# Second attention: one unrolled pipeline over sequences, row-tiled scores, row sums from a column of ones

## The edit

`cross_stage` is rewritten as one straight program of 51 slots, four to a sequence. In the slots of a sequence b, each engine also does the steps of its neighbours: the gathering, normalising, rounding and projecting of sequence b + 2 or b + 1, and the mixing, second rounding, second projection and moments of sequences b - 1 to b - 3. The whole work on rows is thus done one sequence at a time.

- Scores: four matmuls over 32 rows of the array each (two heads in each 16 + 16 rows) replace one over all 128 rows with 16 heads spread; they write four banks. The keys are spread over 2 heads, with the scale in the mask of pairs.
- Row sums: the values get a 17th column of ones, so the product with the probabilities also gives the sum. ACT no longer accumulates.
- Mask and maximum: one `tensor_tensor_reduce` for each head adds the mask and takes the maximum; a small operation negates the four maxima of a group.
- All copies of the turned probabilities are on ACT. Rounding uses two DVE operations in fp32, with the multiplication in the first of them; ACT's copy takes the rounding constant off.
- POOL issues the fetches of sequences 0 and 1, spreads keys and values, and issues the rest of the fetches before the first deviation.

The core of the diff; in the longer pieces only the new lines and the unchanged lines between them are shown:

```diff
--- before.py
+++ after.py
...
-HPB = P // HD1
-STRIDE = P + HD1
+PAIR = 2
+ROWS = P // GROUPS
+WITH_SUM = HD1 + 1
...
-        qb = [m.sb(f"qb{i}", [P, CB, P]) for i in range(2)]
-        kz = [m.sb(f"kz{i}", [P, H1, P]) for i in range(2)]
-        vz = [m.sb(f"vz{i}", [P, CB, HPB * STRIDE]) for i in range(2)]
-        sm = [m.sb(f"sm{g}", [P, HG, P]) for g in range(GROUPS)]
-        probs = [m.sb(f"d_probs{g}", [P, HG, P]) for g in range(GROUPS)]
-        pT = [m.sb(f"d_pT{g}", [P, HG, P]) for g in range(GROUPS)]
-        negmax, rsum, rinv = (m.sb(n, [P, 2, H1]) for n in ("d_negmax", "d_rsum", "d_rinv"))
+        qT = [m.sb(f"d_qT{i}", [P, CB, P]) for i in range(2)]
+        kz = [m.sb(f"kz{i}", [P, CB, PAIR, P]) for i in range(2)]
+        vs = [m.sb(f"vs{i}", [P, H1, WITH_SUM]) for i in range(2)]
+        sm = [m.sb(f"sm{i}", [P, GROUPS, HG, P]) for i in range(2)]
+        probs = [m.sb(f"d_probs{i}", [P, GROUPS, HG, P]) for i in range(2)]
+        pT = [m.sb(f"d_pT{i}", [P, HG, P]) for i in range(GROUPS)]
+        high, negmax = m.sb("d_high", [P, 2, GROUPS, HG]), m.sb("d_negmax", [P, 2, GROUPS, HG])
+        rinv = m.sb("d_rinv", [P, 2, H1])
...
+        s_bank = [banks[i] for i in (7, 6, 1, 0)]
+        p_bank, o_bank = banks[2:4], banks[4][:, 0:H1 * WITH_SUM].rearrange("p (h d) -> p h d", h=H1)
+        row_bank = (banks[5], banks[7])
+        turned_at = [b[:, 0:C].rearrange("p (c s) -> p c s", c=CB) for b in row_bank]
+        made_at = [b[:, C:2 * C] for b in row_bank]
+        qT_at = banks[5][:, 0:C].rearrange("p (c s) -> p c s", c=CB)
...
+        def has(b):
+            return 0 <= b < B
+        def slots(step):
+            for n in range(-2 * GROUPS, (B + 2) * GROUPS + 3):
+                step(n, n // GROUPS, n % GROUPS)
+        def lagging(do, n):
+            if 0 <= n < GROUPS * B:
+                do(n, n // GROUPS, n % GROUPS)
...
+                def yqT_copy(b, which):
+                    act.wait_ge(turned[which], b + 1)
+                    wait_past(act, made[which], b)
+                    act.activation(yqT[which][:, :, :], turned_at[which], ACT.Identity, bias=unmagic[:, :]).then_inc(yqT_out[which], 1)
+                def q_scale(b):
+                    act.wait_ge(made[0], b + 1)
+                    act.activation(y[:, b, :], made_at[0], ACT.Copy, scale=step_x[:, 0, b:b + 1]).then_inc(q_done, 1)
+                def qT_copy(b):
+                    act.wait_ge(qT_made, b + 1)
+                    wait_past(act, s_made, GROUPS * (b - 1))
                     for c in range(CB):
+                        t = act.activation(qT[b % 2][:, c, :], qT_at[:, c, :], ACT.Identity, bias=bias_col[:, c:c + 1], scale=k.w_step[:, c:c + 1])
+                    t.then_inc(qT_out, 1)
+                def exps(b, g):
+                    act.wait_ge(max_done, GROUPS * b + g + 1)
+                    wait_past(act, pT_made, GROUPS * (b - 2) + g + 1)
                     for h in range(HG):
+                        t = act.activation(probs[b % 2][:, g, h, :], sm[b % 2][:, g, h, :], ACT.Exp, bias=negmax[:, b % 2, g, h:h + 1])
+                    t.then_inc(exp_done, 1)
+                def pT_copy(n, b, g):
+                    act.wait_ge(pT_made, n + 1)
+                    wait_past(act, mixed, n - GROUPS + 1)
+                    act.activation(pT[g][:, :, :], p_bank[n % 2][:, :].rearrange("p (h s) -> p h s", h=HG), ACT.Copy).then_inc(pT_out, 1)
+                def step(n, b, g):
+                    if has(b):
+                        exps(b, g)
+                    if g == 0 and has(b + 1):
+                        q_scale(b + 1)
+                    if g == 1 and has(b - 2):
+                        yqT_copy(b - 2, 1)
+                    if g == 2 and has(b + 1):
+                        qT_copy(b + 1)
+                    if g == 3 and has(b + 2):
+                        yqT_copy(b + 2, 0)
+                    lagging(pT_copy, n - 2)
+                slots(step)
...
+                def turn_y(b, which):
+                    pe.wait_ge(yq_done[which], b + 1)
+                    if which == 0:
+                        wait_past(pe, qT_out, b)
+                    else:
+                        pe.wait_ge(sm_done, GROUPS * min(b + 2, B - 1) + 1)
+                        wait_past(pe, r_scaled, b)
                     for c in range(CB):
+                        t = pe.transpose(turned_at[which][:, c, :], y[:, b, P * c:P * (c + 1)], k.ident[:, :])
+                    t.then_inc(turned[which], 1)
+                def project(b, which):
+                    pe.wait_ge(yqT_out[which], b + 1)
                     for c in range(CB):
+                        t = pe.matmul(made_at[which], yqT[which][:, c, :], k.w_qT[:, which, c, :], start=(c == 0), stop=(c == CB - 1))
+                    t.then_inc(made[which], 1)
+                def turn_q(b):
+                    pe.wait_ge(q_done, b + 1)
+                    for c in range(CB):
+                        t = pe.transpose(qT_at[:, c, :], y[:, b, P * c:P * (c + 1)], k.ident[:, :])
+                    t.then_inc(qT_made, 1)
+                def scores(b):
+                    pe.wait_ge(qT_out, b + 1)
+                    pe.wait_ge(kz_done, b + 1)
+                    wait_past(pe, sm_done, GROUPS * b)
+                    wait_past(pe, r_scaled, b - 2)
+                    for c in range(CB):
+                        for g in range(GROUPS):
+                            i = GROUPS - 1 - g
+                            rows = slice(ROWS * i, ROWS * (i + 1))
+                            t = pe.matmul(s_bank[g][:, PAIR * P * c:PAIR * P * (c + 1)], qT[b % 2][rows, c, :],
+                                          kz[b % 2][rows, c, :, :].rearrange("p h s -> p (h s)"), start=(c == 0), stop=(c == CB - 1),
+                                          skip_group_check=True)
+                            if c == CB - 1:
+                                t.then_inc(s_made, 1)
+                def turn_p(n, b, g):
+                    pe.wait_ge(exp_done, n + 1)
+                    wait_past(pe, pT_out, n - 1)
+                    for h in range(HG):
+                        t = pe.transpose(p_bank[n % 2][:, P * h:P * (h + 1)], probs[b % 2][:, g, h, :], k.ident[:, :])
+                    t.then_inc(pT_made, 1)
+                def mix(n, b, g):
                     if g == 0:
+                        pe.wait_ge(vs_done, b + 1)
+                        wait_past(pe, o_out, b)
+                    pe.wait_ge(pT_out, n + 1)
+                    for i, h in enumerate(heads_of(g)):
+                        t = pe.matmul(o_bank[:, h, :], pT[g][:, i, :], vs[b % 2][:, h, :], start=(g == 0 and i == 0),
+                                      stop=(g == GROUPS - 1 and i == HG - 1), skip_group_check=True)
+                    t.then_inc(mixed, 1)
+                def step(n, b, g):
+                    if g == 0 and has(b):
+                        scores(b)
+                    lagging(turn_p, n - 2)
+                    if g == 0 and has(b + 1):
+                        project(b + 1, 0)
+                    if g == 1:
+                        if has(b + 1):
+                            turn_q(b + 1)
+                        if has(b - 2):
+                            turn_y(b - 2, 1)
+                    if g == 2 and has(b - 2):
+                        project(b - 2, 1)
+                    if g == 3 and has(b + 2):
+                        turn_y(b + 2, 0)
+                    lagging(mix, n - 3)
+                slots(step)
...
+                def keys(b):
+                    wait_past(pool, s_made, GROUPS * (b - 1))
+                    pool.tensor_tensor(kz[b % 2][:, :, :, :], k.keys1[:, :, P * b:P * (b + 1)].unsqueeze(2).to_broadcast([P, CB, PAIR, P]),
+                                       pair_mask[:, :].unsqueeze(1).unsqueeze(3).to_broadcast([P, CB, PAIR, P]), ALU.mult).then_inc(kz_done, 1)
+                def values(b):
+                    wait_past(pool, mixed, GROUPS * (b - 1))
+                    pool.tensor_copy(vs[b % 2][:, :, 0:HD1], k.vals1[:, b, :].rearrange("p (h d) -> p h d", d=HD1)).then_inc(vs_done, 1)
...
+                fetch(0)
+                fetch(1)
+                pool.wait_ge(consts_in, 48)
+                pool.wait_ge(sums_set, 4)
+                keys(0)
+                values(0)
+                fetch(2)
+                keys(1)
+                values(1)
+                for b in range(3, B):
+                    fetch(b)
+                for b in range(2):
+                    spread(b)
+                    add_bias(b)
+                for b in range(B):
+                    if b + 2 < B:
+                        spread(b + 2)
+                        keys(b + 2)
+                        add_bias(b + 2)
+                    if 0 < b < B - 1:
+                        values(b + 1)
+                    if has(b - 2):
+                        add_rows(b - 2)
...
+                def normal(b):
```

(234 more changed lines are left out.)

106 lines of the change are left out of this document (4 added, 102 removed).

## What the kernel has to compute

```python
def _L1_xattn_ref(x, cond, mask, wq, bq, wk, bk, wv, bv, wo, bo):
    ...
    B, N, C = x.shape            # 8, 128, 256
    L = cond.shape[1]            # 128
    H = NUM_HEADS                # 16
    D = C // H                   # 16
    q = _w8a8_linear(x, wq, bq).reshape(B, N, H, D).transpose(0, 2, 1, 3)
    k = (cond @ wk.T + bk).reshape(B, L, H, D).transpose(0, 2, 1, 3)
    v = (cond @ wv.T + bv).reshape(B, L, H, D).transpose(0, 2, 1, 3)
    scores = jnp.einsum('bhnd,bhld->bhnl', q, k) * inv_sqrt_d + mask[:, None]
    attn = jax.nn.softmax(scores, axis=-1)
    o = jnp.einsum('bhnl,bhld->bhnd', attn, v)
    o = o.transpose(0, 2, 1, 3).reshape(B, N, C)
    return _w8a8_linear(o, wo, bo)
```

## Where the time went without the edit

| | us |
|---|---|
| median of 3 runs (932.07 to 932.88) | 932.71 |
| the profiled execution | 931.65 |
| its span in the profile | 929.7 |
| busy in the span: PE, PEld, DVE, ACT, POOL | 753.7, 643.8, 523.8, 387.5, 406.6 |
| busy from 600 to 660 us: PE, DVE, ACT, POOL | 58.2, 48.6, 52.0, 31.3 |

### Its profile

One profiled execution on the slowest core, in us unless ns is written; L12 is line 12 of the kernel. 1 busy time (PEld: TensorE's weight loads), 2 busy tenths in 40 slices (PEclk: granted clock), 3 DMA queues, 4 the chain that ended last, 5 costly groups with the idle time before them and its releaser, 6 DMA issues. The chain is left out here.

```text
span 929.7 us, 14365 instructions
## 1 busy us (share of the span) xinstructions
PE 753.7 (81%) x4487; PEld 643.8 (69%) x4503; DVE 523.8 (56%) x1003; ACT 387.5 (42%) x1058; POOL 406.6 (44%) x342
## 2 busy tenths in 40 slices
PE   5416999999997408999999960599849879999996
PEld 4215788888886407888888850377637668988885
DVE  6985666565654562333333327688764768734344
ACT  6804555555554343333333331588735221122210
POOL 0023844343433284369760008555333237654542
PEclk9858999999999557999999995799958999999999
DMA  8022000000000921779661013000012176233311
GB/s 309 10 99 78 1 2 1 0 0 0 0 0 9 374 98 35 266 257 337 234 249 35 24 32 106 1 1 0 1 36 75 62 183 163 89 93 120 111 31 45
DMA packets 38439, 82.95 MB, mean 89 GB/s; under 512 B 6545, under 2 KB 19217, under 8 KB 38321
## 3 DMA queue, kind: packets, MB, share of 16 engines
q1 hardware_dynamic: 25360, 57.86, 19.4%
q0 software_dynamic: 5856, 17.96, 5.6%
q10 hardware_dynamic: 7168, 6.43, 2.2%
HBM read 75.94 MB, written 9.31 MB: 92 GB/s over the span
## 5 line engine op out<-in xcount | busy, mean ns | idle before, releaser
L85 POOL TENSOR_TENSOR e_h_lo<-e_hid,e_h_hi 128x512 fp32r<-128x512 f32 x48 | 67.3, 1403 | 89.9 <-DVE e_h_hi L2024 88.8
L1812 ACT ACTIVATE e_silu<-e_ring 128x512 f32<-128x512 f32 x48 | 28.7, 598 | 141.2 <-PE e_ring L94 141.2
L1952 DVE TENSOR_TENSOR e_gated<-e_ring,e_silu 128x512 f32<-128x512 f32 x48 | 33.2, 692 | 87.0 <-PE e_ring L94 87.0
L92 PE MATMUL e_ring<-e_yT_hi,e_w_hi 128*128 128x512 f32 x192 | 76.6, 399 | 5.6 <-DVE e_gated L1952 3.4
L689 POOL TENSOR_TENSOR probs_n<-probs,rinv 128x512 f32<-128x512 f32 x32 | 33.3, 1042 | 107.2 <-DVE rinv L757 107.2
L93 PE MATMUL e_ring<-e_yT_lo,e_w_hi 128*128 128x512 f32 x192 | 76.4, 398 | 0.0
L94 PE MATMUL e_ring<-e_yT_hi,e_w_lo 128*128 128x512 f32 x192 | 75.9, 396 | 0.0
L903 POOL TENSOR_TENSOR c_w_lo<-c_w_lo,c_w_hi 128x1024 fp32r<-128x1024 f32 (+2 forms) x36 | 74.9, 2112 | 1.6 <-DMA c_w_hi<-in_pack 1.6
L92 PE MATMUL gu_ps<-c_w_hi,xT_hi 128*128 x184 | 74.1, 403 | 1.1 <-DVE xT_lo L85 1.1
L1246 DVE TENSOR_TENSOR hid<-gu_ps,silu 128x256 f32<-128x256 f32 x92 | 35.8, 389 | 60.2 <-ACT silu L972 60.2
L94 PE MATMUL gu_ps<-c_w_hi,xT_lo 128*128 x184 | 68.4, 372 | 0.0
(11 more groups left out here) (316 smaller groups left out, 2343.4 us busy)
## 6 DMA issues: line engine op xcount, KB each, us to landing
c_w_lo<-in_pack SPq DMA_DIRECT2D x32, 512.0 KB, 6.6
c_w_hi<-in_pack POOLq DMA_DIRECT2D x20, 512.0 KB, 7.3
pack<-in_pack SPq DMA_DIRECT2D x24, 384.0 KB, 3.1
e_share<-c_rows SPq DMA_DIRECT2D x16, 384.0 KB, 5.1
e_share<-c_rows SPq DMA_DIRECT2D x16, 256.0 KB, 5.1
c_w_lo<-in_pack SPq DMA_DIRECT2D x8, 384.0 KB, 9.4
x_slots<-in_zeros SPq DMA_DIRECT2D x1, 2944.0 KB, 11.4
y_slots<-ys ACTq DMA_DIRECT2D x23, 128.0 KB, 3.5
```

Source lines behind the costliest of these rows:

```text
L85: return eng.tensor_tensor(out, x, high.bitcast(fp32), ALU.subtract)
L92: pe.matmul(out, sh, mh, start=first, stop=False, skip_group_check=True)
L1812: act.activation(silu[n % 2][:, :], bank(n, 0)[:, :], ACT.Silu).then_inc(silu_done, 1)
L1952: dve.tensor_tensor(gated[n % EARLY_HALVES][:, :], bank(n, 1)[:, :], silu[n % 2][:, :], ALU.mult).then_inc(gated_done, 1)
```

## Expected

VectorE (DVE) was taken as the limit: eight sequences at 7.9 us (63), front row work 20, back 26, tail 7, in all 116 us, ending the stage 15 us later than before; 948 us predicted, range 926 to 968.

## Measured

The kernel now needs 2.4% more time.

| | before | after |
|---|---|---|
| median, us | 932.80 (932.07 to 933.53) | 957.69 (951.29 to 959.66) |
| span of the profiled execution, us | 929.7 | 955.5 |
| first masked score, us in the span | 598.51 | 589.10 |
| end of VectorE's last operation in the stage, us | 688.46 | 712.56 |

The changed kernel is slower, by a ratio of 1.0242 (95% interval 1.0197 to 1.0288), 24.9 us by the medians. The span grows by 25.8 us and the end of the stage moves by 24.1 us, so nearly all of it lies in this stage.

A forecast was written before the change was run, and what follows sets the result against it.

The forecast's parts named there:

- The direction and the time: Whole kernel: 948 us, range 926 to 968; chances faster 0.27, same 0.07, slower 0.66.
- The start: Ahead of the loop: first deviation behind all sixteen fetches, about 580 us; first masked score at 587.5, a gain of 11 us.
- VectorE as the limit: Whole changed stage: nearly all row work, some 6.6 us a sequence, shares VectorE (DVE) with the masks, making it the limit.
- The mask term: Loop, VectorE: sixteen small operations at 0.3 us plus 0.3 us a group for negation, 6.0 us a sequence against 5.5 before.
- The wait for the scores: Loop: score banks are single and their matmuls wait for VectorE's whole slot, 1.2 us exposed a sequence.
- The conflicts with POOL: Loop: VectorE's conflicts with POOL add 0.7 us a sequence.
- The sum: Stage from first masked score: loop 63 us, front row work 20, back 26, tail 7; 116 us, ending at 703.5.
- the latency of the tail: End of the stage, behind the loop: the tail's latency adds 7 us.

## Afterwards

### Why the prediction was right in direction and range, and where its steps missed

**The main cause.** The change made the kernel 24.9 us slower (932.8 to 957.7 us), and about 16 us of that goes with TensorE's clock. In the new pipeline the products with the probabilities move 17 columns instead of 128, and the granted clock fell to 0.66 of the full one from 589 to 644 us and to 0.50, 1.2 GHz, from 644 to 700 us. The cost shows as VectorE's waits for TensorE: 24.8 us for the scores of the eight sequences and 12.8 us for the products of the last ones. With the products made 136 columns wide again, and nothing else of the pipeline undone, the clock was 0.82 to 0.87, the two waits fell to 19.6 and 4.2 us, and the kernel took 941.6 us, 16.1 us less, although TensorE was given more columns. With half of the products left out they fell to 19.9 and 2.6 us and the kernel took 942.6 us, at a clock of 0.56 to 0.67 up to 680 us and 0.84 behind it. VectorE's own work in the loop was 81 to 82 us in all three kernels, so both gains came from TensorE.

**The cause within the cause.** The narrow product is a part of the cause and not the whole: widened, it gave the clock back, but put alone into the loop before it left the clock at 1.00 and the time unchanged (ratio 0.999, 0.997 to 1.001). The new pipeline also has row-tiled scores, which take less than a third of the time, and waits between its steps. With six unused matmuls ahead of each group of products, and the products still narrow, the clock from 644 us rose from 0.50 to 0.88. The Trainium skill, "TensorE: Matmul & The Clock Gate", Part 1, says that the gate follows how busy the engine has been of late. By the profile's busy time this case does not bear that out: 56.00 us busy of 56.00 at a clock of 0.50. Whether the row tiling or the waits are the other part of the cause was not tried.

**The direction and the time: right.** Forecast were 948 us, 926 to 968, and slower; measured were 957.7 us. The direction does not hang on the clock, as the kernel was 8.7 us slower with the clock mostly back. That the time came so near is partly luck: about 16 of the 24.9 us come from a clock that the sum did not have, and an error the other way made room for them.

**The start: right.** The prediction put the first masked score at 587.5 us, because POOL issues all sixteen fetches before the first deviation; it came at 589.1, with the stage itself about 0.9 us later. The cost shows in one wait: VectorE idles 16.2 us for the first deviation, whose input it had finished at 563.5 us.

**VectorE as the limit: right for the middle of the loop, wrong for its end.** The prediction named VectorE for the whole loop and did not ask what thinner work would do to TensorE's clock. In the middle it holds: from 644.4 to 658.8 us VectorE waited for nothing but the scores, 2.6 us of 14.4, and the sequence before took as long although TensorE then had idle time. The half clock costs little there, since only the scores stand between two steps of VectorE: with the 136 column products two sequences there took 13.2 and 13.3 us and a third, at a clock of 0.79, 14.7; with half of the products left out it was 14.0. At the end, where VectorE has less other work, TensorE was the limit: from the first mask of the last sequence to the end of the stage it was 25.4 us (687.14 to 712.56), and 19.6 with the 136 column products (680.36 to 699.94). There remain 8.7 us (941.6 - 932.8) over the kernel before. By the traces, VectorE's own work from the first masked score to the end of the stage is some 11 us more than before (81.8 us against 70.7), its waits for TensorE are some 7 us longer, and the earlier start takes about 9 us off. No run isolated this part.

**The mask term: too high.** The prediction took 0.3 us for each small operation and 6.0 us a sequence. The read-out of the accumulator (83 ns) overlaps the next operation, and one mask followed another after 0.21 us; a group with its negation took 1.05 us (589.10 to 590.15), 4.2 us a sequence. Against the 5.5 us of the two large operations before, this part is a gain.

**The wait for the scores: too low.** Forecast were 1.2 us a sequence; measured were 24.8 us in eight waits, 3.1 each. At half the clock the sixteen score instructions of a sequence take 2.09 us; with the 136 column products and the clock back they took 1.15, and the waits fell to 1.3 us in the middle of the loop. All eight together fell only to 19.6 us, as the first three stayed near 3 to 5 us, so the clock is shown for about a third of this miss. The row tiling itself works: at the full clock two score instructions of 128x512 took 0.86 us before the next operation began, so the columns of sixteen with 256, one after the other, would take an estimated 3.4 us; with row tiling the next operation began after 1.07 us (628.03 to 629.10), 3.2 times less. The Trainium skill, "TensorE: Matmul & The Clock Gate", Part 3, gives 3.07 times for four row tiles; the trace agrees.

**The conflicts with POOL: right in size.** Forecast were 0.7 us a sequence. The negation, 0.17 us elsewhere, takes 1.02 us where it meets the spreading of the keys:

```profile
648.53 1.04 POOL L1489 TENSOR_TENSOR kz<-keys,pair_mask 128x512 f32<-128x512 f32 x1
...
648.58 1.02 DVE L1571 TENSOR_SCALAR d_negmax<-d_high 128x4 f32<-128x4 f32 x1
```

Eight VectorE operations met one of POOL's in this way, for 5.7 us in all more than the same operations take elsewhere, or 0.7 us a sequence. The Trainium skill, "SBUF — State Buffer", section "SBUF: two separate sides", says that GpSimd and VectorE, the latter in some of its operations only, take a shared pair of ports for a whole instruction, and that the other is blocked until then; here the negation ends 0.03 us after POOL's operation, as that has it.

**The sum: close, with two errors that cancel in part.** From the first masked score to the end of the stage 116 us were forecast and 123.5 measured (589.1 to 712.6). The masks were 1.8 us a sequence cheaper, 14 us in all, and the waits for the scores 1.9 dearer, 15 us. For the waits for the last products, 12.8 us, the sum had at most its 7 us for the latency of the tail.

### What to carry to other kernels

When a change takes columns from TensorE's matmuls or puts waits between them, read the granted clock of the stage afterwards, and price the stage at both levels beforehand: a busy share of 100% says nothing of the rate, nor that the engine is the limit. Fewer columns alone were hardly a gain here, where each product still loads its 128x128 weights: at the full clock eight instructions with 17 columns took 0.97 us and eight with 128 took 1.06, and at half of it the narrow ones took 1.73. An engine that sets the pace can still lose its time in waits for another, so add up its waits by what they wait for, in the loop and behind it. And before ends of a stage are folded into its loop, add up which engine would then do all of it: here VectorE's own work with its gaps was nearly 12 us a sequence (13.2 less a wait of 1.3) against a loop of 8.8.

### What the runs showed of the hardware that was not expected

- TensorE without idle time at half its clock, for 56 us; and the clock higher, 0.82 to 0.88, with more columns in the same loop.
- A VectorE operation with an accumulator output, 128x128 from PSUM, repeats every 0.21 us, although its read-out is an instruction of 83 ns of its own.
- The products of a group, eight instructions with 128x128 fp32 weights, take 0.97 us at the full clock with 17 columns and 1.06 us with 128.
